# First layer of a fused eight-core block: order of the first four chunks, place of the residual sum, last chunk in halves

**Profiler page.** How to read it: one execution, slowest core, us unless ns; L and a number is a source line. 1 busy time by engine, 2 the same in 40 slices (tenths; PEclk the granted TensorE clock), 3 DMA queues, 4 the chain that set the end, 5 groups by cost and what they waited for, 6 DMA issues and landing times. The chain is left out here.

```text
span 224.3 us, 3950 instructions; the slowest of 8 cores (221.3 to 224.3 us)
## 1 busy us (share of the span) xinstructions
PE 199.5 (89%) x1184; PEld 147.7 (66%) x1184; DVE 163.0 (73%) x448; ACT 143.2 (64%) x431; POOL 121.7 (54%) x151
## 2 busy tenths in 40 slices
PE   7497999967999899999998759959999899999990
PEld 6163768956899798999786528828778444555450
DVE  2376769899999999999899356366991254478925
ACT  3256799968989798999866557254899543322200
POOL 7253144698967998686653364171699421130302
PEclk9766999999999999999999996995899999999999
DMA  5999803200230013100000140000000008997011
GB/s 81 301 313 346 313 6 90 53 0 1 62 83 4 0 31 89 25 0 3 1 0 3 20 123 0 3 0 1 0 0 0 0 12 181 213 218 140 0 47 48
DMA packets 8741, 15.77 MB, mean 70 GB/s; under 512 B 1707, under 2 KB 5520, under 8 KB 7984
## 3 DMA queue, kind: packets, MB, share of 16 engines
q1 hardware_dynamic: 8322, 15.41, 26.3%
q10 hardware_dynamic: 398, 0.12, 0.3%
HBM read 12.58 MB, written 0.59 MB: 59 GB/s over the span
## 5 line engine op out<-in xcount | busy, mean ns | idle before, releaser
L1256 POOL TENSOR_TENSOR relu_sq<-relu 128x512 f32<-128x512 f32 x23 | 24.2, 1075 | 27.4 <-ACT relu L1206 27.4
L1206 ACT ACTIVATE relu<-bank 128x512 f32<-128x512 f32 x36 | 20.7, 596 | 19.5 <-PE bank L1103 19.1
L1125 PE MATMUL bank<-hid,dn 128*128 128x512 f32 x64 | 30.2, 593 | 0.0
L1363 DVE TENSOR_TENSOR hid<-bank,relu_sq 128x512 f32<-128x512 f32 x16 | 10.9, 691 | 18.4 <-PE bank L1120 18.4
L380 PE MATMUL bank<-squares,k_sq 128*128 128x128 f32 x128 | 18.1, 284 | 5.5 <-DVE k_sq L638 5.4
L496 ACT ACTIVATE x_tok<-bank,rstd 128x128 f32<-128x128 f32 x64 | 18.1, 365 | 4.6 <-issue 4.0
L133 POOL TENSOR_TENSOR norm_rstd<-norm_var_eps,norm_power 128x4 f32<-128x4 f32 x16 | 19.0, 1185 | 2.0
L380 PEld LDWEIGHTS bank<-squares,k_sq 128*128 128x128 f32 x128 | 15.5, 191 | 6.7 <-DVE k_sq L638 6.6
L760 POOL TENSOR_TENSOR diff<-x_ch_sb 128x512 f32<-128x512 f32 x16 | 19.2, 1200 | 1.2 <-ACT x_ch_sb L502 1.2
L148 ACT ACTIVATE x_tok<-z,norm_rstd 128x128 f32<-128x128 f32 x56 | 17.9, 403 | 3.0 <-POOL norm_rstd L133 3.0
L1101 PE MATMUL bank<-x_hi,up_hi 128*128 128x512 f32 x36 | 19.0, 527 | 0.0
(11 more groups left out here) (216 smaller groups left out, 492.9 us busy)
## 6 DMA issues: line engine op xcount, KB each, us to landing
weights_wide<-combine_rows SPq DMA_DIRECT2D x8, 512.0 KB, 14.2
x_ch<-in_xT SPq DMA_DIRECT2D x3, 1024.0 KB, 14.1
h_stacked<-h_hi SPq DMA_DIRECT2D x24, 64.0 KB, 2.0
up_raw<-in_up SPq DMA_DIRECT2D x1, 1152.0 KB, 17.1
dn<-in_dn SPq DMA_DIRECT2D x1, 1152.0 KB, 19.8
x_ch<-in_xT SPq DMA_DIRECT2D x2, 512.0 KB, 7.4
h_stacked<-h_lo SPq DMA_DIRECT2D x12, 64.0 KB, 2.0
expert_select_raw<-in_select SPq DMA_DIRECT2D x1, 768.0 KB, 5.4
```

Source lines behind the costliest of these rows:

```text
L1125: e.matmul(O[c][:, :], m["dn"][:, j, :], src[:, :], start=(g % NB == 0), stop=(g in (NB - 1, NB2 - SB - 1)), skip_group_check=True).then_i ...
L1206: e.activation(r[g % NR][:, :], U[g % 3][:, :], ACT.Relu).then_inc(s_r, 1)
L1256: e.tensor_tensor(h2[g % NH][:, :], r[g % NR][:, :], r[g % NR][:, :], ALU.mult).then_inc(s_h2, 1)
```

**Old kernel.**

- time, median of 3: 227.6 us (227.19 to 227.99)
- time of the profiled execution: 226.27 us
- its span on the slowest core (core 6): 224.3 us
- spans of the eight cores: 221.3 to 224.3 us
- mean granted TensorE clock: 0.952 to 0.972
- PE busy: 199.5 us (89%)
- DVE busy: 163.0 us (73%)
- ACT busy: 143.2 us (64%)
- POOL busy: 121.7 us (54%)
- last instruction of the first layer: starts at 126.93 us
- first instruction of the second layer: starts at 127.51 us

**Reference program.**

```python
delta = softplus(x @ Wdelta + bdelta)                 # (b, t, 32)
B_bar = delta * (x @ Wb + bb)
A_cum = clip(cumsum(delta * A_log, axis=1), -20, 20)  # A_log = -softplus(A)
A_shift = A_cum moved one step later, zero first
h   = exp(A_cum) * cumsum(B_bar * exp(-A_shift), axis=1)
x1  = layernorm(x + h @ Wc + bc + x @ Wd + bd)
xr, xk = mu * x1 + (1 - mu) * x1_prev                 # for r and for k
z   = x1 + sigmoid(xr @ W_r.T) * (relu(xk @ W_k.T)**2 @ W_v.T)
x2  = layernorm(z)
# then, on the core's own 4 batches: attention-like block with batch statistics
# over all tokens (from the Gram matrix of x2), and a mixture of experts
```

**Patch.**

- `y` of chunk 1 comes right behind y of chunk 0: `b_pre(2)` and `delta_pre(3)`, which stood between them, go behind it or a step later, and `delta_pre(4)` with its softplus a step later.
- Chunks 2 and 3 take the stacked state: part 1 of the state is split into high and low as the units are, 12 DMAs copy it, and y of these chunks has 4 matmuls in place of 12. Chunks 0 and 1 stay as they were.
- `residual(c)` stands a step later, ahead of `stats2(c)`; `x_tok` has four buffers in place of three.
- The minus mean of the second norm is made on VectorE for the two chunks that need it, on GpSimd no longer.
- The last chunk goes from the v product to the Gram matrix in two halves of 256 tokens (`finish`, `stats_half`, `root_half`); its second half of v is written to the bank of k, and the late weights are turned in the bank of r.

```diff
--- before.py
+++ after.py
@@ -103,7 +103,7 @@
         self.mv = [sb(f"mv{k}", [P, TT, 2]) for k in range(2)]
         self.ve, self.rstd, self.nm, self.nmr = ([sb(f"{n}{k}", [P, TT]) for k in range(2)] for n in (
             "var_eps", "rstd", "minus_mean", "minus_mean_rstd"))
-        self.power, self.eps, self.minus = sb("power", [P, TT]), sb("eps", [P, TT]), sb("minus_one", [P, TT])
+        self.power, self.eps = sb("power", [P, TT]), sb("eps", [P, TT])
         self.stats_done, self.mv_done, self.ve_done, self.rstd_done, self.nm_done, self.nmr_done, self.normed, self.power_set = (
             sem(n) for n in ("stats_done", "mv_done", "var_done", "rstd_done", "minus_mean_done", "minus_mean_rstd_done",
                              "normed", "power_set"))
@@ -111,24 +111,40 @@
     def setup(self, pool):
         pool.memset(self.power[:, :], -0.5).then_inc(self.power_set, 1)
         pool.memset(self.eps[:, :], EPS).then_inc(self.power_set, 1)
-        pool.memset(self.minus[:, :], -1.0).then_inc(self.power_set, 1)
-        pool.wait_ge(self.power_set, 3)
+        pool.wait_ge(self.power_set, 2)
+
+    def stats_half(self, dve, c, par, src, h):
+        ks = range(h * TT // 2, (h + 1) * TT // 2)
+        for k in ks:
+            dve.bn_stats(self.parts[par][:, k, :], src[:, k, :]).then_inc(self.stats_done, 1)
+        dve.wait_ge(self.stats_done, TT * c + ks[-1] + 1)
+        dve.wait_ge(self.ve_done, c - 1)
+        for k in ks:
+            dve.bn_aggr(self.mv[par][:, k, :], self.parts[par][:, k, :]).then_inc(self.mv_done, 1)
+
+    def root_half(self, pool, c, par, h):
+        at = slice(h * TT // 2, (h + 1) * TT // 2)
+        pool.wait_ge(self.mv_done, TT * c + at.stop)
+        pool.tensor_tensor(self.ve[par][:, at], self.mv[par][:, at, 1], self.eps[:, at], ALU.add).then_inc(self.ve_done, 1)
+        pool.wait_ge(self.normed, TT * (c - 1))
+        pool.wait_ge(self.ve_done, c + 1 + h)
+        pool.tensor_tensor(self.rstd[par][:, at], self.ve[par][:, at], self.power[:, at], ALU.pow).then_inc(self.rstd_done, 1)
 
     def stats(self, dve, c, par, src):
         for k in range(TT):
             dve.bn_stats(self.parts[par][:, k, :], src[:, k, :]).then_inc(self.stats_done, 1)
         dve.wait_ge(self.stats_done, TT * (c + 1))
         need(dve, self.ve_done, c - 1)
-        need(dve, self.nm_done, min(c - 1, OCH))
         for k in range(TT):
             dve.bn_aggr(self.mv[par][:, k, :], self.parts[par][:, k, :]).then_inc(self.mv_done, 1)
+        if c < OCH:
+            dve.wait_ge(self.mv_done, TT * (c + 1))
+            dve.tensor_scalar(self.nm[par][:, :], self.mv[par][:, :, 0], -1.0, None, ALU.mult).then_inc(self.nm_done, 1)
 
     def root(self, pool, c, par):
         pool.wait_ge(self.mv_done, TT * (c + 1))
         pool.tensor_tensor(self.ve[par][:, :], self.mv[par][:, :, 1], self.eps[:, :], ALU.add).then_inc(self.ve_done, 1)
         need(pool, self.normed, TT * (c - 1))
-        if c < OCH:
-            pool.tensor_tensor(self.nm[par][:, :], self.mv[par][:, :, 0], self.minus[:, :], ALU.mult).then_inc(self.nm_done, 1)
         pool.wait_ge(self.ve_done, c + 1)
         pool.tensor_tensor(self.rstd[par][:, :], self.ve[par][:, :], self.power[:, :], ALU.pow).then_inc(self.rstd_done, 1)
         if c < OCH:
@@ -141,6 +157,8 @@
         if c < OCH:
             act.wait_ge(self.nmr_done, c + 1)
         for k in range(TT):
+            if c == NCH - 1 and k == TT // 2:
+                act.wait_ge(self.rstd_done, c + 2)
             if c < OCH:
                 act.activation(dst[:, k, 0:D], src[:, k, :], ACT.Identity, bias=self.nmr[par][:, k:k + 1],
                                scale=self.rstd[par][:, k:k + 1]).then_inc(self.normed, 1)
@@ -189,7 +207,7 @@
         junk = sb("square_unused", [P, TT, D], BF16)
         ss, ve1, rstd1 = (two(n, (P, TT)) for n in ("square_sum", "var1_eps", "rstd1"))
         power = sb("power1", [P, TT])
-        x1k = [sb(f"x1_tok{k}", [P, TT, D]) for k in range(3)]
+        x1k = [sb(f"x1_tok{k}", [P, TT, D]) for k in range(4)]
         x1T = two("x1_ch_sb", (P, BC, T + 1))
         diff, xr, xk, kr, k2 = (two(n) for n in ("diff", "xr", "xk", "k_relu", "k_sq"))
         th = two("tanh_half_r", (P, TT, D))
@@ -276,15 +294,15 @@
             e.dma_start(m["dn"][:, :, :], t["dn"]).then_inc(dn_in, 16)
 
 
-            for u in range(1, NU):
+            for u in range(NU):
                 to = hs[:, u % 2 * UTOK:(u % 2 + 1) * UTOK].bitcast(F32).rearrange("p (g j t) -> p g j t", g=2, t=T)
                 need(e, y_mm, UCH * (u - 1))
+                g = slice(0 if u else 1, 2)
                 for j in range(P // HID):
                     for r, (src, done) in enumerate(((hh, s_hh), (hl, s_hl), (hh, s_hh))):
-                        e.wait_ge(done, u)
-                        of_batch = src[HID * j:HID * (j + 1), :].bitcast(F32)
-                        e.dma_start(to[HID * r:HID * (r + 1), :, j, :],
-                                    of_batch.rearrange("p (g t) -> p g t", g=2)).then_inc(stacked[u][j // 2], 16)
+                        e.wait_ge(done, u + 1)
+                        of_batch = gv(src[HID * j:HID * (j + 1), :].bitcast(F32))
+                        e.dma_start(to[HID * r:HID * (r + 1), g, j, :], of_batch[:, g, :]).then_inc(stacked[u][j // 2], 16)
 
         @block.tensor
         def _(e):
@@ -333,7 +351,7 @@
             def y(c, p):
                 if c > 0:
                     y_x(c, p)
-                if c < UCH:
+                if c < BC:
                     y_early(c, p)
                     return
                 e.wait_ge(stacked[c // UCH][c % 2], 16 * 6)
@@ -349,7 +367,7 @@
                 need(e, x2_copied, in_bank["x2"])
                 in_bank["x1"] += 1
                 for k in range(TT):
-                    last = e.transpose(X1[:, k * P:(k + 1) * P], x1k[c % 3][:, k, :], sq("ident"))
+                    last = e.transpose(X1[:, k * P:(k + 1) * P], x1k[c % 4][:, k, :], sq("ident"))
                 last.then_inc(x1_turned, 1)
 
             def left_by_delta(bank):
@@ -377,21 +395,26 @@
                 e.wait_ge(s_k2, c + 1)
                 need(e, s_vr, c)
                 for k in range(TT):
-                    last = e.matmul(VP[:, k * P:(k + 1) * P], k2[p][:, k * P:(k + 1) * P], sq("W_v"), start=True, stop=True)
+                    to = KP if c == NCH - 1 and k >= TT // 2 else VP
+                    last = e.matmul(to[:, k * P:(k + 1) * P], k2[p][:, k * P:(k + 1) * P], sq("W_v"), start=True, stop=True)
+                    if c == NCH - 1 and k == TT // 2 - 1:
+                        last.then_inc(v_mm, 1)
                 last.then_inc(v_mm, 1)
 
             def turn_weights(_):
-                e.wait_ge(s_k2, NCH)
+                e.wait_ge(s_th, NCH)
                 e.wait_ge(late_ready, 6)
                 for b in range(3):
-                    last = e.transpose(KP[:, b * P:(b + 1) * P], m["wrows"][:, b, :], sq("ident"))
+                    last = e.transpose(RP[:, b * P:(b + 1) * P], m["wrows"][:, b, :], sq("ident"))
                 last.then_inc(weights_turned, 1)
 
             def gram(c, p):
                 if c == 0:
                     left_by_delta(GP)
-                e.wait_ge(n2.normed, TT * (c + 1))
+                e.wait_ge(n2.normed, TT * (c + 1) if c < NCH - 1 else TT * c + TT // 2)
                 for k in range(TT):
+                    if c == NCH - 1 and k == TT // 2:
+                        e.wait_ge(n2.normed, TT * (c + 1))
                     last = e.matmul(GP[:, 0:D + 1], normed(c)[:, k, 0:D], normed(c)[:, k, :], start=(c == 0 and k == 0),
                                     stop=(c == NCH - 1 and k == TT - 1), skip_group_check=True)
                 last.then_inc(gram_mm, 1)
@@ -428,8 +451,8 @@
             e.wait_ge(edges_set, EDGES)
             steps([
                 (3, r_pre), (("later", 5), b_pre), (("part", 0, 19), raw_v), (("part", 1, 0), b_pre),
-                (("part", 1, 19), raw_v), (("part", 2, 1), b_pre), (0, y), (("part", 3, 0), delta_pre), (3, value),
-                (("part", 4, 1), delta_pre), (1, turn_x1), (("part", 0, 21), turn_weights), (2, k_pre), (6, gram),
+                (("part", 1, 19), raw_v), (0, y), (("part", 2, 0), b_pre), (3, value), (1, turn_x1),
+                (("part", 3, 1), delta_pre), (("part", 4, 2), delta_pre), (("part", 0, 21), turn_weights), (2, k_pre), (6, gram),
                 (6, turn_x2)
             ])
             e.wait_ge(dn_in, 16)
@@ -473,12 +496,12 @@
                              scale=minus_decay).then_inc(s_ep, 1)
 
             def h_high(i):
-                u = part(i)[0]
+                u, _, at = part(i)
                 e.wait_ge(s_h, i + 1)
-                if u > 1:
+                if u > 0:
                     for q in range(2):
                         e.wait_ge(stacked[u - 1][q], 16 * 6)
-                e.activation(hh[:, :], h[:, :], ACT.Copy).then_inc(s_hh, 1)
```

(68 more changed lines are left out.)

**Effect.** The kernel now needs 3.8% more time.

| | before | after |
|---|---|---|
| time, median | 227.6 us | 235.95 us |
| ratio to before, 95% interval | | 1.0384 (1.0303 to 1.0465) |
| time of the profiled execution | 226.27 us | 235.39 us |
| its span, slowest core | 224.3 us (core 6) | 233.6 us (core 7) |
| mean granted clock, by core | 0.952 to 0.972 | 0.929 to 0.947 |

A forecast was written before the change was run, and what follows sets the result against it. The first layer, ending at a barrier near 127 us, was taken as bounded by VectorE in its middle. Gains of 0.3 (residual sum), 1.5 (front) and 0.8 (tail) sum to 2.6 us, so 225.0 us, range 222.6 to 228.2.

The forecast's parts named there:

- Copies behind the loads: Front, y of chunk 2: if its six copies land behind dn, near 29.5 us, it ends near 29.9, not 27.
- strongest way to the other side: Front: copies land later than 29.5 us, TensorE and ScalarE wait 2 to 3 us more; 228.6 us, no separate chance.
- The other wait that it named there: Front: ScalarE stands at the next high part, which now waits for all twelve copies; no separate size.
- narrow matmuls: Front, y of chunks 2 and 3: each drops 1.44 us of these, as four stacked ones take 0.64.
- y of chunk 1 earlier: Front: y of chunk 1, which ended at 25.7 us, can come some 3 us earlier; front counted 1.5 in all.
- The later residual sum, 0.3 us: Middle of the first layer, bounded by VectorE: stage order can free little, so 0.3 us gain counted.
- The tail, 0.8 us: Last k_sq to Gram copy, 8.7 us in series: halves overlap four engines but cost VectorE more; 0.8 us gain.

**Why the prediction was wrong.**

The prediction forecast 2.6 us of gain and the kernel lost 8.4 us (227.6 to 235.95 us). The main cause: the copies that stack the state of chunks 2 and 3 wait in the DMA queue behind the loads of the later weights, and TensorE waits 6.7 us for them ahead of y of chunk 2 and runs at half clock for some 7 us after. With these two chunks put back on the unstacked state the kernel took 232.26 us, 3.7 less; with the weight loads issued behind the copies 231.92 us, 4.0 less, the copies landing in 1.9 us where they took 7.5; and the kernel before with the stacked state alone took 3.7 us more than without it (ratio 1.0156, 1.0123 to 1.019). That is nearly half of the loss and its largest part, if not by much: the softplus that ScalarE now runs behind the first tanh gave back 2.2 us when put back alone and 3.8 with the state unstacked too. What is left, about 1.4 us, goes with the new order of the front.

Point by point:

- **Copies behind the loads.** The prediction saw the mechanism and sized it wrongly. It took the load of dn, the last of the weight loads, as landing at 29.5 us (9.4 and 19.8 give 29.2), from the 19.8 us that it took on core 6 of the kernel before, and let y of chunk 2 end at 29.9. On core 3 of that same execution the load took 22.5 us, and in the trace of the kernel after 20.5 to 22.7 us on the eight cores: on the slowest one it landed near 33, the copies behind it, and y of chunk 2 ended at 35.05 us. One core's landing time was taken for eight, and the metric is the slowest. The prediction had this as its strongest way to the other side, but with 2 to 3 us more of waiting and 228.6 us in all. The other wait that it named there, ScalarE's at the next high part, did not come: that instruction started at 36.10 us, right behind the squares.
- **What a wait does to the clock.** It was left out. After the wait the granted clock was half (0.57 in the mean of 28 to 40 us). The kernel before with the stacked state alone shows it most plainly: clock 1.00 from 24 to 28 us, a wait of 7.9 us from 27.5 us on, and 0.50 from 32 to 36 us. Five groups of matmuls between 33.9 and 40.8 us took 1.12, 1.07, 1.94, 2.08 and 1.27 us, where the same ones take 0.64, 0.60, 1.07, 1.02 and 1.05 at full clock: 3.1 us more. So a wait of 6.7 us cost nearly 10 on TensorE by this estimate, against 2.9 us of narrow matmuls saved.
- **The order of softplus.** This term is missing from the sum altogether. The diff moved the softplus of unit 3 from step 2 to step 3 of ScalarE's list, behind the first tanh; the trace of the kernel after shows two more table loads of 1.28 us, and the squares of chunk 3 starting 3.1 us behind the end of its y. With the softplus alone put back the kernel took 233.79 us, 2.2 less; with the state unstacked as well 228.4 us, 3.8 less than with the state unstacked alone (3.6 by the ratios). The row of a load is in agreement with the Trainium skill, "ScalarE: Activation LUTs", section "What ACT_TABLE_LOAD costs", which gives about 1283 ns for a load. The same section of the Trainium skill adds about 1380 ns of drain to every switch, and here the trace differs: the exp ahead of the load ended at 44.61 us, the load at 45.91, and the next instruction started at 45.92, so the switch cost 1.3 us. The same page of the Trainium skill, section "Table sets: the hidden batching unit", puts exp and tanh in one set and ln and exp in another, and the trace agrees: exp behind tanh needed no load, ln did.
- **y of chunk 1 earlier.** The prediction expected chunk 1 some 3 us earlier and counted little of it. With the stacked state and the softplus put back it did end 3.6 us earlier on core 7 (21.1 for 24.7 us), and nothing of it arrived: with this order, the later residual sum and the halves the kernel took 228.4 us, ratio 1.0057 (1.0016 to 1.0097), without this order 226.73, ratio 0.9995 (0.9961 to 1.0028). TensorE ran dry behind chunk 1 (2.64 of 4 us busy) and four of the eight cores then had a lower clock. By the two ratios the order costs about 1.4 us, by their intervals anything from nothing to 3; that the clock carries it is seen beside it in the profiles and was not isolated.
- **The later residual sum, 0.3 us.** Not found: with this, the halves and nothing else of consequence the ratio is 0.9995 (0.9961 to 1.0028), a gain of 0.9 us at most where 1.1 was counted for it and the halves together.
- **The tail, 0.8 us.** The halves won nothing: 8.74 us from the last k_sq to the Gram copy in the kernel before, 8.88 with the later residual sum and the halves alone. VectorE took 5.7 us from the start of the last k_sq to the last statistics, where it took 4.7 before. About 0.6 us of that is the residual sum of chunk 14, which now stands between; the prediction did not count that here. About 0.5 us is that eight groups of half operations took 3.22 us and the four whole ones 2.74, which the prediction named and priced too low. The 0.9 us that GpSimd, ScalarE and TensorE won behind it only paid for that.

The parts do not quite add: undone one after the other they carry ratios of 1.0384, 1.0214 (state), 1.0057 (softplus) and 0.9995 (order), and the softplus gives back 2.2 us while the copies are waited for, and 3.6 to 3.8 when they are not, a difference that lies within the noise. What stays open is whether the copies were held by their place in the queue or by the share of the DMA engines that the loads took, and so how much a queue of its own for the copies would give; it wasn't tried. By the Trainium skill, "DMA: Bandwidth & Descriptors", section "Queues, rings and completion order", ScalarE's issues go through another row of rings and the engines take turns between rows; no run here shows that.

**What to carry to other kernels.**

Before small copies are put on a path that others wait for, look at what is still under way in the same queue at that moment, on all cores, and price the landing by the slowest of them: a copy of 2 us took 7.5 behind 2.3 MB of loads that nobody needed yet. When a stage is moved in the list of an engine that works in order, go through the lists of the other engines too: here the move of one softplus past the first tanh cost 2.2 to 3.8 us in table loads and late squares. And an idle stretch of TensorE is to be priced with the slower matmuls behind it.

**What the runs showed of the hardware.**

- A wait of 6.7 us on TensorE was followed by about 7 us at half clock (matmul groups of 0.64 us took 1.12), which raised its price by nearly half. With the stacked state alone the clock was 1.00 ahead of a wait of 7.9 us and 0.50 at its end.
- The clock can also stay at half under load: with the weight loads behind the copies, core 3 had 0.50 from 12 to 32 us though TensorE was busy for 3.8 to 4.0 of every 4 us from 16 us on, and its y of chunk 2 started at 31.7 us, where six other cores had it between 25.8 and 28.0. That core was the slowest of its execution (231.2 us), and the eight spread over 5.4 us. It is no mark of that run: in the kernel after core 6 had 0.50 to 0.51 from 12 to 32 us, TensorE busy for 11.79 of the last 12. Its copies had landed by the time it came to y of chunk 2 (31.75 us), it waited for none, and it was the fastest of its execution (228.6 us).
- Moving the weight loads did not make the queue's price vanish, it passed it on: the next unit's first copies took 7.2 us to land on core 7 in place of 2.1.
